# One state later: the logarithm of a softplus on ScalarE and the sum that follows it on GpSimd

### What is the reference?

```python
u = silu(conv(in_proj @ ctx) + conv_b)
x_dbl = x_proj @ u                              # low-rank step, B and C
delta = softplus(dt_proj @ x_dbl[:16] + dt_b)   # 512 channels
for t in range(512):                            # 16 states per channel
    state = state * exp(delta_t * A) + delta_t * u_t * B_t
    y_t = sum(state * C_t)
x = x + (y + D * u) * silu(layernorm(x))
h = layernorm(x)
out = x + w_down @ (silu(w_gate @ h) * (w_up @ h))
```

### What does the change do?

The function that held the exponential and the logarithm becomes two. The exponential stays in slot 13; the logarithm goes to slot 14, behind that slot's `tanh_gate` and behind the decays of state 14. The sum on GpSimd goes from the start of slot 14 to the start of slot 15, behind the scaling of state 14. In the preparation of the very first unit the order is as it was.

```diff
-            def soften_more(u):
+            def soften_exp(u):
                 act.wait_ge(dt_read, 2 * (u + 1))
                 nc.scalar.activation(tmp[:], tmp[:], ACT.Exp, scale=-1.0).then_inc(soft_step, 1)
+            def soften_ln(u):
                 act.wait_ge(soft_step, 2 * u + 1)
                 nc.scalar.activation(tmp[:], tmp[:], ACT.Ln, bias=1.0).then_inc(soft_step, 1)
...
                     if prepares and n == 13:
-                        soften_more(u + 1)
+                        soften_exp(u + 1)
+                    if prepares and n == 14:
+                        soften_ln(u + 1)
...
                 for n in range(NST):
-                    if prepares and n == 14:
+                    if prepares and n == 15:
                         step_u(u + 1, 1 - h)
                     if scans:
                         scale(u, h, b, n)
```

More of the change, by code:

```diff
@@ L670, in _ @@
             soften(0, 0, 1)
-            soften_more(0)
+            soften_exp(0)
+            soften_ln(0)
             decays(0, 0, 0)
```

### Where does the old version spend its time?

One profiled execution on the slowest core, in us unless ns is written; L12 is line 12 of the kernel. 1 busy time (PEld: TensorE's weight loads), 2 busy tenths in 40 slices (PEclk: granted clock), 3 DMA queues, 4 the chain that ended last, 5 costly groups with the idle time before them and its releaser, 6 DMA issues.

```text
span 951.0 us, 12539 instructions
## 1 busy us (share of the span) xinstructions
PE 723.0 (76%) x3968; PEld 549.1 (58%) x3968; DVE 715.0 (75%) x1027; ACT 452.2 (48%) x1012; POOL 630.5 (66%) x374
## 2 busy tenths in 40 slices
PE   2402202698799888899799779888899868999997
PEld 2201102587557664778367655777377727876883
DVE  4599879978797779967996989877996797831220
ACT  5556824764456535663376335653576244301100
POOL 4477899777777668778676977777776868730000
PEclk8555555799889999999899999999999979999999
DMA  8686575596547753595459554775378545941420
GB/s 330 207 292 189 174 251 145 132 274 192 142 91 228 231 167 89 164 300 184 101 135 273 177 144 114 223 254 167 89 198 232 161 129 154 266 136 50 150 90 22
DMA packets 59796, 167.50 MB, mean 176 GB/s; under 512 B 6976, under 2 KB 7360, under 8 KB 59728
## 3 DMA queue, kind: packets, MB, share of 16 engines
q1 hardware_dynamic: 33808, 72.28, 22.7%
q10 hardware_dynamic: 17856, 65.02, 19.6%
q0 software_dynamic: 8064, 29.36, 17.2%
HBM read 124.43 MB, written 12.85 MB: 144 GB/s over the span
## 4 chain that ended last, share of the span: by engine, by line
PE 41%; DVE 27%; issue 13%; ACT 11%; POOL 3%; DMA 3%; SPq 1%; ACTq 1%; DVEq 1%; POOLq 0%
PE ps L463 26%; PE ps L443 11%; DVE st L913 6%; DVE st L894 5%; DVE st L908 4%; ACT ps_da L604 3%; DVE ps_du L879 2%; ACT gate L535 2%; DVE ps L859 2%; DVE gu L963 1%; PE ps L410 1%; DMA low_parts<-gu 1%; DMA brow<-bc_rows 1%; POOL st L747 1%; PE ps L388 1%
## 5 line engine op out<-in xcount | busy, mean ns | idle before, releaser
L747 POOL TENSOR_TENSOR st<-st,crow 128x1024 f32<-128x1024 f32 x128 | 317.2, 2515 | 163.0 <-ACT carry L611 88.2
L463 PE MATMUL ps<-xhigh,whigh 128*128 128x256 f32 x1024 | 322.4, 315 | 48.7 <-DVE gu L963 37.7
L604 ACT ACTIVATE ps_da<-delta,decay 128x255 f32<-128x255 f32 (+1 forms) x512 | 221.2, 468 | 251.4 <-DVE st L913 130.8
L463 PE MATMUL ps<-xhigh,wlow 128*128 128x256 f32 x1024 | 294.2, 287 | 0.0
L463 PE MATMUL ps<-xlow,whigh 128*128 128x256 f32 x1024 | 293.7, 287 | 0.0
L443 PE MATMUL ps<-wd,gu 128*128 128x512 f32 x512 | 249.5, 620 | 24.7 <-DVE x L969 23.0
L463 PEld LDWEIGHTS ps<-xhigh,whigh 128*128 128x128 f32 x1024 | 198.5, 194 | 77.9 <-issue 40.7
L463 PEld LDWEIGHTS ps<-xlow,whigh 128*128 128x128 f32 x1024 | 199.5, 195 | 14.2 <-issue 14.1
L463 PEld LDWEIGHTS ps<-xhigh,wlow 128*128 128x128 f32 x1024 | 198.6, 194 | 0.0
L913 DVE TENSOR_TENSOR_SCAN st<-ps_da,carry,st 128x256 f32<-128x256 f32 x256 | 174.9, 732 | 2.7 <-DVE st L894 2.2
L443 PEld LDWEIGHTS ps<-wd,gu 128*128 128x128 f32 x512 | 94.9, 200 | 118.6 <-issue 99.1
(11 more groups left out here) (73 smaller groups left out, 546.8 us busy)
## 6 DMA issues: line engine op xcount, KB each, us to landing
wlow<-low_parts ACTq DMA_DIRECT2D x124, 512.0 KB, 4.2
acc<-st POOLq DMA_DIRECT2D x56, 512.0 KB, 6.0
brow<-bc_rows SPq DMA_DIRECT2D x64, 256.0 KB, 4.3
crow<-bc_rows SPq DMA_DIRECT2D x64, 256.0 KB, 3.4
gu<-in_w_gu SPq DMA_DIRECT2D x10, 512.0 KB, 5.8
low_parts<-gu SPq DMA_DIRECT2D x10, 512.0 KB, 5.1
xch<-in_x SPq DMA_DIRECT2D x4, 1024.0 KB, 8.0
wd<-in_w_down SPq DMA_DIRECT2D x8, 512.0 KB, 5.8
```

The lines of the kernel that those rows point to most:

```text
L463: mm = nc.tensor.matmul(bank[:, i * L:(i + 1) * L], weights, data[:, k, :], start=(k == 0 and m == 0), stop=(k == DT - 1 and m == 2))
L604: a = nc.scalar.activation(ps_da[i][:, e, 1 - h:], delta[h][:, et, 1 - h:], ACT.Exp, scale=decay[:, et, n:n + 1])
L747: nc.gpsimd.tensor_tensor(s[:], s[:], crow[n // 2 % 2][:, n % 2:n % 2 + 1, :].broadcast_to([P, ET, L]), ALU.mult).then_inc(scaled, 1)
```

### How long did it take before?

| what | value |
|---|---|
| time, median of 3 runs | 952.22 us (951.22 to 953.24) |
| the profiled execution, and its span | 952.83 us, 951.0 us |
| TensorE matmul busy | 723.0 us (76%) |
| VectorE busy | 715.0 us (75%) |
| GpSimd busy | 630.5 us (66%) |
| ScalarE busy | 452.2 us (48%) |
| chain that ended last | PE 41%, DVE 27%, issue 13%, ACT 11%, POOL 3%, DMA 3% |

### What was predicted before the run?

No single engine was full; ScalarE set the pace in state 13, with VectorE and TensorE waiting. Some 2 us in each of six units and perhaps 1 us in the first, about 12 us, gave 940.5 us (934 to 948).

### Faster or slower?

Run time went down by 2.6%.

The changed kernel takes 928.22 us (median of 4 runs, 927.52 to 929.01), the kernel before, run beside it, 952.73 us. The ratio is 0.974, 95% interval 0.9717 to 0.9764: faster by 24.5 us, twice the forecast 12 us. The profiled execution took 927.52 us, its span is 925.7 us against 951.0 us. TensorE's granted clock is not the cause: at 0.886 of full speed, averaged over the run, one run of the changed kernel took 928.56 us, and four runs of the kernel before at 0.887 took 950.46 to 952.52 us.

What follows compares the result with a forecast made beforehand.

Steps and rivals of the forecast that it cites:

- The first term: Six units that prepare a successor and run tiles: most of VectorE's 5.38 us tanh wait goes, net some 2 us each.
- The first unit: The unit that prepares a successor but runs no tiles: perhaps 1 us saved.
- The step that failed: GpSimd's step sum, behind state 14's scaling, still ends near the last scan's end, before VectorE's product of step and input.
- The way to the slower side: At seven unit ends the sum ends too late, VectorE waits 2 to 3 us more: about 962 us; slower chance 0.10.

### Why the prediction fell short

**The cause.** Moving the logarithm on ScalarE is the whole of the change's gain: with that part alone the kernel took 926.4 us beside 951.8 us, the same ratio (0.974) as with both parts. It acts in two ways, and the forecast had one of them. (A unit is half a batch and has a slot for each of 16 states; in the first halves, the units with h = 0, ScalarE also copies out the last value of each state, the carry, and GpSimd waits for that copy before it scales the state.) The first way: the tanh of a feed-forward tile and the decays of state 14 no longer stand behind the logarithm and its two table loads, which is worth some 10 us. The second: ScalarE's copies of the carries come earlier too, so GpSimd is less far behind in the h = 0 units, and VectorE's product of step and input, which opens the next unit, no longer runs beside two of GpSimd's scalings. Beside two of them it took 5.7 us, alone it takes 1.23 us. This way alone, got by only holding GpSimd back in the kernel before, is worth 12.1 us (939.7 instead of 951.8 us). In the changed kernel the moved sum does the same, as it leaves GpSimd with nothing to run just then; on top of the logarithm's move it brings nothing more.

**The first term was right, and near in size.** The forecast saw a wait of 5.38 us for the tanh in slot 14 shrink and put 2 us net on each of the six units that run tiles and prepare a successor. Slot 14 shrank by 2.7 to 2.9 us in all six. In the units with h = 1 nearly all of it stayed (slot 15 took 6.31 us before and 6.30 us after in the second of them; only in the first did it give 0.2 us back). In those with h = 0 slot 15 gave back 1.8 us in the first and 2.15 us in the other two (5.22 to 7.37 us up to the product, through a tanh wait of 1.64 instead of 0.23 us and a wait of 0.89 instead of 0.16 us for the sum). Net, that is 2.5 to 2.7 us in the three units with h = 1, 1.1, 0.65 and 0.65 us in those with h = 0, and 10.4 us in all, against 12 us forecast with the first unit. The 2 us were taken from TensorE's wait of 1.97 us; most of the 5.38 us less the 1 to 2 us that the forecast itself put back would have been more, and that the mean came so near is partly luck. TensorE shows the term too: its stalls behind VectorE's product fell in total from 37.7 to 20.8 us.

**The first unit gave nothing.** Some 1 us had been put on it. Its product fell from 5.66 to 1.23 us, but the next input then waited 5.10 us for the rows of B from memory (1.50 us before) and started at 136.21 us, where it had started at 135.50 us.

**The step that failed** is the one behind the sum: the forecast had the product of step and input start in time and put nothing on its length, without a reason. It took as fixed what the row it read gave as 3.25 us, from a unit with h = 1 like all its rows, and the page before as 4.25 us in the mean; no row it gave is from a unit with h = 0. The product is no fixed piece. Its shortest instance before was 1.234 us, with GpSimd idle ahead of the first unit, its median 4.49 us, and the other seven fall into two classes by what GpSimd ran beside it: one scaling at the ends with h = 1 (3.32 us), two at those with h = 0 (5.66 to 5.75 us). Both inputs of this instruction lie in SBUF, while VectorE's inputs of the states read one operand from PSUM, and all 128 of those took 1.19 to 1.23 us, though GpSimd is busy for 66% of the span. In its record, a held instruction looks busy and not idle, so no wait pointed at it.

What shows that it was held: with nothing moved in the kernel before, but GpSimd kept from scaling state 14 until the product was done, the four h = 0 products took 1.23 us each and the kernel 939.7 instead of 951.8 us. And with one GpSimd instruction of 1.88 us put behind the sum in the changed kernel, the same four took 2.91 us each and the kernel 935.5 us instead of 928.2 us. The Trainium skill's page "SBUF — State Buffer" has the rule: by "Who interferes with whom" a VectorE instruction with two SBUF inputs contends with a GpSimd instruction that reads SBUF, and by "Summary: rules for kernel authors" the second of the two to issue is blocked until the first has finished. The traces agree: in the run with the added instruction the product ended 1.09 us after it, about its own length alone.

**What this was worth.** The four h = 0 products took 17.9 us less. In the first unit none of it arrived: for the rows of B the next input started 0.7 us later than before. Behind the third of the four, 3.0 us went to an issue wait (3.30 us after, where the next input had waited 0.26 us). From the product's start to the next input the three later ends gained 4.5, 1.4 and 4.5 us, 10.4 us together. Slots 1 and 2 of the units that they open took another 1.2 to 1.5 us less each, 4.0 us together: VectorE had waited 0.75 to 0.99 us for a tanh in each slot 1, and after the change it did not. With GpSimd only held back in the kernel before, the three slots 1 shrank too, by 0.8 to 1.1 us, so that this comes with the shorter product. With the 10.4 us of the first term, and less the 0.7 us, this makes 24.1 of the 25.3 us of span.

**The way to the slower side was real and small.** The forecast named a sum that ends too late, 2 to 3 us at each of seven unit ends, and wrote about 962 us for it; with the saving lost, seven times 2 to 3 us on 952.2 us would be 966 to 973 us. With the sum moved alone, and the logarithm left in place, the product did wait 2.52 us for it at an h = 0 end; but it was then free to take 1.23 us, and even that kernel was faster, 946.6 us. With both parts the wait was 0.89 to 0.97 us in the later h = 0 units, and none at the ends with h = 1.

### What carries over to other kernels?

Look at the minimum, median and maximum of every instruction on the chain before it goes into a sum as a constant: one shape with lengths of 1.23, 3.3 and 5.7 us points to an instruction that something holds up, and the timeline of the other engines at those moments says what. A change of order on one engine (here ScalarE) can change which instructions of two others meet, so follow its releases one step further than the wait that it removes. And where a held instruction covers other waits, expect some of them, here for rows from memory and for issue, to appear once it is free.

### What did the runs show of the hardware that was not expected?

Two scalings of GpSimd back to back held the product through both: 4.94 us for the two, and the product of 5.68 us ended 1.10 us after them. The second scaling also waits on semaphores, but the last of its waits, for a carry copied by 532.23 us, was met before the first scaling ended at 532.62 us. Where GpSimd's next instruction was the pair sum, which waits for the scaling itself, the product got in between: before, at an h = 1 end, the scaling ran from 430.03 to 432.41, the product ended at 433.50, 1.09 us later, and the pair sum beside it took 3.26 us instead of some 2.4 us. That the wait makes this difference is read from these instances; no run tested it.

At the start of one unit, and for VectorE of no other, engines sat for microseconds with nothing to wait for that the profile shows. In the kernel before TensorE did so for 3.90 us and VectorE, under its long product, not at all; after, both did, VectorE for 3.30 us ahead of its first input and TensorE as here (timeline of the changed kernel):

```profile
522.21 0.38 PE L463 MATMUL ps<-xhigh,whigh 128*128 128x256 f32 x1 [3.33 <-issue]
```

In the program the unit loop turns back at that point (its body holds two units and runs twice), and VectorE showed 2.9 us there with GpSimd held back, 2.6 us with the sum moved alone and 3.5 us with the logarithm moved alone. The Trainium skill's page "Runtime: NRT & Kernel Launch" says in "Instruction fetch mechanics" that a taken branch to a target outside the fetched window stalls until the target has been fetched. No run here took the loop away, so that this is the cause is argued and not shown.
